# Holding the loads of later chunks until three quarters of the first have landed

**Profile.** The page is one execution under the profiler, slowest core; times in us unless marked ns, Lnnn a source line. Parts: engine busy times, 40 slices in busy tenths (PEclk is TensorE's granted clock), DMA queues, the critical chain, the costliest instruction groups (busy, mean ns, idle before and its releaser), DMA issues. The chain is left out here.

```text
span 319.6 us, 5562 instructions; the slowest of 8 cores (316.1 to 319.6 us)
## 1 busy us (share of the span) xinstructions
PE 293.0 (92%) x2186; PEld 115.2 (36%) x2186; DVE 142.6 (45%) x306; ACT 254.3 (80%) x275; POOL 24.5 (8%) x34
## 2 busy tenths in 40 slices
PE   4897988999899999799999999999999999999793
PEld 4445232232222222223323233332234444454682
DVE  0458758866565332855352782401530323002530
ACT  1366789999999999969999999999998779672200
POOL 4010000000000000600005000000500002000200
PEclk9799799999999999979999999999999999999999
DMA  7999998296000000000000000000000000000011
GB/s 156 287 338 352 272 333 314 71 280 245 3 0 0 2 0 2 0 3 0 2 0 2 0 3 0 35 0 7 28 2 0 35 33 2 10 23 35 1 37 38
DMA packets 5704, 23.58 MB, mean 74 GB/s; under 512 B 1049, under 2 KB 1194, under 8 KB 4778
## 3 DMA queue, kind: packets, MB, share of 16 engines
q1 hardware_dynamic: 5368, 23.09, 22.4%
q10 hardware_dynamic: 306, 0.08, 0.1%
HBM read 21.07 MB, written 2.10 MB: 72 GB/s over the span
## 5 line engine op out<-in xcount | busy, mean ns | idle before, releaser
L411 ACT ACTIVATE probs<-ps 128x1024 f32<-128x1024 f32 x256 | 242.2, 1032 | 22.4 <-PE ps L734 20.9
L752 PE MATMUL ps<-probs,c_wide 128*32 128x512 f32 x1024 | 132.3, 612 | 0.0
L734 PE MATMUL ps<-q_in,key_t 27*128 27x512 bf16 x512 | 50.8, 385 | 11.2 <-ACT probs L411 9.8
L734 PEld LDWEIGHTS ps<-q_in,key_t 27*128 27x128 bf16 x512 | 14.1, 91 | 83.3 <-issue 81.7
L752 PEld LDWEIGHTS ps<-probs,c_wide 128*32 128x32 f32 x1024 | 23.7, 109 | 41.8 <-issue 34.0
L643 PE MATMUL ps<-w_eff,y_t 128*128 128x512 f32 x144 | 38.4, 407 | 0.0
L643 PEld LDWEIGHTS ps<-w_eff,y_t 128*128 128x128 f32 x144 | 25.6, 188 | 9.5 <-issue 4.5
L1253 DVE SCALAR_TENSOR_TENSOR y<-ps,y_stat,y 128x512 f32<-128x512 f32 x8 | 6.0, 751 | 51.3 <-PE ps L643 44.7
L357 POOL TENSOR_TENSOR y<-y,ffn_bias 128x1024 f32<-128x1024 f32 x4 | 9.5, 2382 | 156.1 <-DVE yc L1220 121.3
L1161 DVE TENSOR_TENSOR w_in_t<-ps,w_in_t 128x512 f32<-128x512 f32 x16 | 11.1, 691 | 22.1 <-PE ps L610 21.6
L352 POOL TENSOR_TENSOR y<-y,attn_bias 128x1024 f32<-128x1024 f32 x4 | 9.9, 2487 | 105.3 <-DVE attn_bias L1152 105.3
(11 more groups left out here) (172 smaller groups left out, 210.3 us busy)
## 6 DMA issues: line engine op xcount, KB each, us to landing
xt<-x_t SPq DMA_DIRECT2D x6, 1024.0 KB, 19.3
w_in_t<-w_t SPq DMA_DIRECT2D x1, 4096.0 KB, 26.9
wo_sb<-wo SPq DMA_DIRECT2D x2, 2048.0 KB, 14.9
xt<-x_t SPq DMA_DIRECT2D x4, 512.0 KB, 9.5
y<-x_own SPq DMA_DIRECT2D x4, 512.0 KB, 14.8
out<-y SPq DMA_DIRECT2D x8, 256.0 KB, 2.0
attn_bias<-bo SPq DMA_DIRECT2D x1, 512.0 KB, 23.5
ffn_bias<-bias_ffn SPq DMA_DIRECT2D x1, 512.0 KB, 26.6
```

Source lines behind the costliest of these rows:

```text
L411: nc.scalar.activation(probs[:, step % PROBS, bass.ts(pair, 2 * N)], ps[:, bank:bank + 2, :].rearrange("p a n -> p (a n)"), ACT.Exp).then_ ...
L734: last = nc.tensor.matmul(ps[:, 2 * (i % SLOTS) + r % 2, :], key_t[rows, bass.ts(kt, P)], q_in[rows, 2 * p + hh, :], start=True, stop=True)
L752: last = nc.tensor.matmul(ps[32 * r:32 * r + 32, SUMS, :], c_wide[:, kt, at:at + 32], probs[:, n % PROBS, bass.ts(r, N)], start=(step % ST ...
```

**Old kernel.**

| what | value |
|---|---|
| time, median of 3 (lowest, highest) | 320.71 us (320.64, 321.49) |
| the profiled execution: its time, span of its slowest core (core 0) | 321.58 us, 319.6 us |
| spans of the 8 cores | 316.1 to 319.6 us |
| busy: TensorE, VectorE, ScalarE, GpSimd | 293.0, 142.6, 254.3, 24.5 us |
| exponentials of ScalarE (256, line 411) | 242.2 us, 1032 ns each |
| first scores (line 734), core 0 | start at 28.38 us |
| issue to landing: pieces of 512 KB, halves of 1 MB, stores of 256 KB (medians) | 9.5, 19.3, 2.0 us |

**Reference program.**

```python
# attention: 32 heads, low rank (12 for queries, 4 for keys and values)
C_q = x @ Wq_d + bq_d
C_kv = x @ Wkv_d + bkv_d
q = (C_q @ W_qk + b_qk).reshape(b, s, NUM_HEADS, KV_LAT)
scores = jnp.einsum('bqhd,bkd->bhqk', q, C_kv) / jnp.sqrt(jnp.asarray(KV_LAT, x.dtype))
attn = jax.nn.softmax(scores, axis=-1)
V = (C_kv @ Wv_u + bv_u).reshape(b, s, NUM_HEADS, HEAD_DIM)
out = jnp.einsum('bhqk,bkhd->bqhd', attn, V).reshape(b, s, NUM_HEADS * HEAD_DIM)
# ... out @ Wo + bo

x = x + _L0_attn_ref(_layernorm(x, axis=-1), ...)
x = x + _L0_ffn_ref(_layernorm(x, axis=-1), ...)   # x @ W.T + bias + the mean of 8 low-rank terms
```

**Change tried.** After issuing the four pieces of chunk 0, SyncE waits until the third of them has landed (its semaphore counts 16) and only then issues the six half-chunk loads and all that follows in its program.

```diff
             for i in range(4):
                 sp.dma_start(xt[:, 0, 2 * i:2 * i + 2, :], x_t[0][:, 2 * i:2 * i + 2, :]).then_inc(x_in[0][i], 16)
+
+            sp.wait_ge(x_in[0][2], 16)
             for c in range(1, CHUNKS):
                 for i in range(2):
                     sp.dma_start(xt[:, c, 4 * i:4 * i + 4, :], x_t[c][:, 4 * i:4 * i + 4, :]).then_inc(x_in[c][i], 16)
```

**Estimate beforehand.** ScalarE's exponentials were taken to pace the kernel from about 28 us, with nothing overlapping before. Up to 0.9 us won against 0.2 to 0.6 us lost summed to about -0.1 us: 320.6 us, range 319.4 to 321.8.

**After the run.** The edit cost 0.73% of the run time.

| | kernel before | kernel after |
|---|---|---|
| time, median of 6 runs (lowest, highest) | 320.82 us (320.09, 321.49) | 323.75 us (322.75, 324.95) |
| profiled execution: span of the slowest core (core 0) | 319.6 us | 321.4 us |
| its spans of all cores | 316.1 to 319.6 us | 315.8 to 321.4 us |

The medians are 2.9 us apart. The recorded ratio is 1.0073, with a 95% interval from 1.0047 to 1.0100, which is 2.3 us: slower, by less than 1%.

The account below looks back on a forecast made before the run.

Parts of the forecast that it names:

- the slack that the prediction gave them: Loads of the later chunks: they can come later, since no wait on x stands after 21 us.
- sharing with the later loads: Chunk 0's fourth piece: without later chunks' traffic it lands near 11.8 us, projections and squares end 0.9 us earlier.
- The empty stretch: Queues after piece three lands: a new load's data starts some 1.7 us after issue, a gap of about 0.5 us.
- Chunk 1 was taken to move at 361 GB/s: Loads of chunk 1, issued after the hold: its 2 MB take 5.8 us at 361 GB/s.
- the prediction's own fork: Chunk 1's second half: by 18 to 20 us if pieces speed up, otherwise at 20.4 to 20.8 us.
- the sum: Whole kernel: possible gain and loss ahead of the first scores nearly cancel, about -0.1 us.
- A shift ahead of the first scores: Before the first scores nothing overlaps, so a microsecond won or lost there reaches the end almost whole.
- The strongest way to the other side: Gap after the hold longer than estimated: chunk 1 lands 1.5 us later, giving 322.2 us; no chance of its own given.
- the two cases of the fork: Chunk 1's second half: up to 0.9 us won if pieces speed up, 0.2 to 0.6 us lost if not.

**Why the prediction was wrong.**

The forecast was 320.6 us, with 319.4 to 321.8 as its range, and 0.16 for slower; the time was 323.75 us. The main cause is chunk 1: its second half landed late behind an empty queue, and TensorE's clock fell in the wait for it. On the five cores that came late, that half landed 2.1 us later on average (21.3 in place of 19.2 us), and the copy of the query latents behind it started 3.9 us later; the other 1.8 us are the clock. Holding only the loads of chunks 2 and 3 left the time as it was (ratio 1.0007), so they do have the slack that the prediction gave them. Ending the hold at the first piece left it as it was too (1.0003), while ending it at the fourth piece made the loss 1.36% in place of 0.73%.

- **If sharing with the later loads slows it, the fourth piece lands near 11.8 us, and the statistics follow 0.9 us earlier: right, and worthless.** On the slowest core it landed at 11.87 us (13.97 before) and the statistics went on 1.66 us earlier. Part of that is luck: the 233 GB/s that pointed at sharing and the landing at 13.97 us are those of this core alone; the seven others moved 301 to 342 GB/s from 7.8 to 12.8 us before the change and had the piece at 11.8 to 12.7 us. Sharing does show in the mean of the eight cores: the piece landed at 11.7 us with nothing queued behind it, and at 12.4 us with the later loads queued from the start or from the first piece on. Turning the latents stands behind the projections of chunk 1's second half in TensorE's program, so the latents, ready at 20.11 us, waited until 25.2 us.
- **The empty stretch was put at 0.5 us: wrong.** It was worked out from a store that took 2.0 us from issue to landing, which was to give first data 1.7 us after the issue, with piece four under way for 1.2 us of them. On the slowest core the loads were issued at 10.56 us, the queues moved 8 GB/s from 11 to 13 us, and then began; piece four had moved nearly all its data by 11 us. The empty stretch was 2 us, and the first data came 2.5 us after the issue. Other cores were faster: with the loads held until the fourth piece had landed, four cores had their first data 0.9 us after the issue and four 2.2 to 2.4 us, and these last four were the late ones. The Trainium skill, "DMA: Bandwidth & Descriptors" (Specifications), puts the first-byte latency of this path near 0.6 us; the 0.9 us come near it, the 2.2 to 2.5 us do not, and the measurement decides.
- **Chunk 1 was taken to move at 361 GB/s: wrong, and this is the largest term.** On the slowest core the two stretches up to the landing moved at 299 and 258 GB/s (352 and 340 before). From issue to landing of the second half went 11.1 us, where the prediction had 7.5; 0.8 of the 3.6 us between them are the later start, the rest is the rate and the landing. The first half of the prediction's own fork, that with faster pieces the second half lands by 18 to 20 us, held on three cores (17.5 to 18.5 us) and failed on five (20.5 to 21.9 us).
- **The clock was not in the sum: a missing term.** On the late cores TensorE had a microsecond of work in four while it waited, its granted clock fell to the 1.2 GHz level, and the projections and squares behind the landing took 1.94 and 1.93 us in place of about 1.07 and 1.04: 1.8 us. With TensorE kept busy by transposes of the identity in both waits, the copy of the query latents followed the landing by 2.19 us in place of 4.03 us on one such core. The time showed less of it: a ratio of 1.0050 in place of 1.0073, with intervals that overlap. The Trainium skill, "TensorE: Matmul & The Clock Gate" (Part 1), says that the array falls to 1.2 GHz when it is idle and returns to 2.4 GHz with work; the trace agrees (granted 0.50 over the 4 us behind the wait, and 1.00 again from 28 us on).
- **A shift ahead of the first scores reaches the end almost whole: too high by a quarter over the late cores.** On the slowest core the copy moved by 3.22 us (1.41 of landing, 1.81 of clock) and the first exponential by 3.47 us, but the span by 1.8 us. Over the five late cores, 4.1 us of start became 3.1 us of span. On the slowest core before the change the granted clock was 0.58 from 32 to 36 us; after it, it was 1.00 from 28 to 44 us. That such dips were lost time before the change fits the other late cores: on the two whose clock had stayed at 1.00 there, what follows the first exponential got only 0.3 us shorter, on the three with dips 0.9 to 1.8 us.
- **The strongest way to the other side, a longer gap that brings the second half 1.5 us later and gives 322.2 us, was the right mechanism** and too small: it lacked the low rate and the clock. It was held for unlikely because the two cases of the fork were taken to cancel.

What stays open is why some cores get their first data so much later than others, and why the rate is low for some microseconds after an empty stretch. On the slowest core the low rate is the larger part. The mean over the cores shows it in the kernels that held all later loads until the third or the fourth piece, and not in those whose queues never ran empty (all held until the first piece, or only chunks 2 and 3 held). It was there also when chunks 2 and 3 were held back until chunk 1 had landed (209 GB/s from 16 to 20 us on one core, and 233 GB/s in the mean from 16 to 17 us, when no later chunk was queued on any core), so the later chunks' own traffic is not the cause.

**What to carry to other kernels.**

Holding back loads to speed up an urgent one is free only if enough stays queued to cover the time from a new load's issue to its first data; here that took 0.9 us on some cores and over 2 us on others, and one piece of 512 KB (1.2 us) was too little, three were enough. No hold tried here made the kernel faster. Before valuing an earlier landing, look for the next load that stands in the same engine's program ahead of the work it would release: here it was that one that set the start. A wait for data on TensorE can cost twice, once for the landing and once for the clock behind it.

**What the runs showed of the hardware.**

- After the queues had stood empty, they were fully busy again (DMA share 0.95 to 1.01) but slower. The mean of the eight cores was 242 to 307 GB/s from 17 to 22 us, against 325 to 354 GB/s in the kernel before.
- The first data of a load issued into an empty queue came either 0.9 us or 2.2 to 2.4 us after its issue (four cores each, in the kernel that held the loads until the fourth piece had landed). In each pair of neighbours there was one of either kind.
- Neighbouring cores came apart. After the change core 1 moved 389 GB/s from 13 to 17 us and had its second half at 17.84 us, while core 0 moved 299 GB/s in that time and had it at 21.64 us. The Trainium skill, "HBM Reference" (Specifications (TRN2)), says that the two cores of a pair share the bandwidth of one HBM domain. That the neighbour takes what the other core lacks fits these numbers, but it is not shown: with chunks 2 and 3 held until chunk 1 had landed, the later core of each pair got its half 0.6 us earlier on average, and the mean over all eight stayed the same (20.2 and 20.1 us).
